# First layer norm: two tiles' roots as one pair, and the order of the two halves of the first low part

**Profile.** How to read it: one execution, slowest core, us unless ns; L and a number is a source line. 1 busy time by engine, 2 the same in 40 slices (tenths; PEclk the granted TensorE clock), 3 DMA queues, 4 the chain that set the end, 5 groups by cost and what they waited for, 6 DMA issues and landing times.

```text
span 1233.9 us, 14608 instructions
## 1 busy us (share of the span) xinstructions
PE 1190.5 (96%) x5842; PEld 991.0 (80%) x5842; DVE 758.4 (61%) x1061; ACT 503.6 (41%) x724; POOL 87.3 (7%) x121
## 2 busy tenths in 40 slices
PE   6999999999999999999999999999999999999992
PEld 6888888778888888888888888888788888778881
DVE  5332358875766756747657657544355436878887
ACT  5322234453433532443444335412315124578861
POOL 3000000000000000000000000000001012432222
PEclk9999999999999999999999999999999999999995
DMA  5221032242043142231421420412331301000001
GB/s 209 103 103 69 1 116 83 76 141 99 35 171 103 40 165 69 94 114 66 137 103 35 171 103 35 171 69 103 131 118 75 137 1 69 25 11 18 18 2 35
DMA packets 16675, 105.45 MB, mean 85 GB/s; under 512 B 2480, under 2 KB 2656, under 8 KB 4832
## 3 DMA queue, kind: packets, MB, share of 16 engines
q1 hardware_dynamic: 16320, 104.50, 23.5%
q0 software_dynamic: 288, 0.02, 0.1%
HBM read 102.38 MB, written 2.11 MB: 85 GB/s over the span
## 4 chain that ended last, share of the span: by engine, by line
PE 89%; DVE 5%; POOL 2%; issue 2%; ACT 1%; DMA 0%; POOLq 0%; ACTq 0%; DVEq 0%
PE psum L1756 54%; PE psum L1926 23%; PE psum L2178 3%; PE psum L1879 2%; PE psum L2161 2%; PE psum L2129 1%; PE psum L1766 1%; DVE stat L994 1%; PE psum L2130 1%; PE psum L2140 1%; PE psum L2083 1%; POOL xff L589 0%; POOL slot L591 0%; POOL xff L587 0%; PE psum L2136 0%
## 5 line engine op out<-in xcount | busy, mean ns | idle before, releaser
L1756 PE MATMUL psum<-slot,xT 128*128 128x512 f32 x1776 | 450.3, 391 | 0.9 <-issue 0.9
L1756 PEld LDWEIGHTS psum<-slot,xT 128*128 128x128 f32 x1776 | 332.4, 188 | 69.5 <-issue 1.3
L1756 PE MATMUL psum<-xT,slot 128*128 128x512 f32 (+1 forms) x768 | 172.8, 384 | 0.6 <-POOL slot L533 0.6
L1926 PE MATMUL psum<-slot,qT 128*128 128x512 f32 x680 | 163.7, 392 | 2.3 <-DVE slot L1164 1.3
L1756 PEld LDWEIGHTS psum<-xT,slot 128*128 128x128 f32 x768 | 140.1, 188 | 29.0 <-POOL slot L533 1.0
L1926 PEld LDWEIGHTS psum<-slot,qT 128*128 128x128 f32 x680 | 126.5, 188 | 28.9 <-issue 3.3
L1926 PE MATMUL psum<-slot,qs 128*128 128x512 f32 x504 | 118.4, 389 | 0.0
L714 ACT CAST slot<-slot_raw 128x2048 fp32r<-128x2048 f32 x39 | 74.8, 1919 | 100.2 <-PE psum L1756 55.9
L1926 PEld LDWEIGHTS psum<-slot,qs 128*128 128x128 f32 x504 | 94.5, 188 | 19.6
L1756 PE MATMUL psum<-xslot,xT 128*128 128x512 f32 x240 | 93.5, 389 | 0.0
L1164 DVE TENSOR_TENSOR slot<-slot_raw,slot 128x2048 fp32r<-128x2048 f32 x39 | 89.0, 2286 | 4.8 <-ACT slot L714 3.6
(11 more groups left out here) (257 smaller groups left out, 1447.8 us busy)
## 6 DMA issues: line engine op xcount, KB each, us to landing
slot_raw<-in_keys_dram SPq DMA_DIRECT2D x25, 1024.0 KB, 4.8
slot_raw<-in_values_dram SPq DMA_DIRECT2D x17, 1024.0 KB, 4.8
xslot_raw<-in_values_dram SPq DMA_DIRECT2D x15, 1024.0 KB, 4.8
xslot_raw<-in_keys_dram SPq DMA_DIRECT2D x7, 1024.0 KB, 4.8
xres<-in_x_dram SPq DMA_DIRECT2D x8, 512.0 KB, 4.4
raw<-in_wq_dram SPq DMA_DIRECT2D x4, 1024.0 KB, 6.9
raw<-in_wk_dram SPq DMA_DIRECT2D x4, 1024.0 KB, 4.7
raw<-in_wv_dram SPq DMA_DIRECT2D x4, 1024.0 KB, 4.7
```

The source lines that it names most:

```text
L1756: ins = nc.tensor.matmul(dst, st(a), mov(c), start=first and n == 0, stop=last and n == 2, skip_group_check=shared)
L1926: ins = nc.tensor.matmul(psum[:, bank0 + m, :], q_part(f, a, c, m), half_rows(k_buf(g, (K_LO if b else K_HI)[f]), c), start=first and b == ...
```

**Starting point.**

| what | value |
|---|---|
| median of three runs | 1236.09 us |
| profiled execution, its own time | 1235.76 us |
| its span in the trace | 1233.9 us |
| TensorE matmul busy | 1190.5 us (96%) |
| VectorE, ScalarE, GpSimd busy | 758.4, 503.6, 87.3 us |
| chain that ended last | TensorE 89%, VectorE 5%, GpSimd 2%, issue 2%, ScalarE 1% |
| granted TensorE clock, each stretch from 0 to 120 us | 1.00 |
| TensorE matmul busy, 14 to 20 us and 20 to 120 us | 5.25 of 6.00 us, 100.00 of 100.00 us |
| ScalarE normalises tiles 0, 1, 2, 3 from | 8.30, 10.31, 14.17, 16.16 us |
| GpSimd's half of the low part (L513) | from 16.21 us, 2.40 us long |
| TensorE's first matmul that reads that half (L1756) | 19.43 us |

**Computes.**

```python
def _layernorm(x, axis=-1, eps=1e-05):
    m = jnp.mean(x, axis=axis, keepdims=True)
    v = jnp.var(x, axis=axis, keepdims=True)
    return (x - m) / jnp.sqrt(v + eps)

q = jnp.einsum('bsd,ed->bse', x, wq)      # x here is _layernorm(x); k_new, v_new alike
...
x = x + _L0_xattn_ref(_layernorm(x), mask, ctx_2048, ctx_2048, wq, wk, wv, wo)
x = x + _L0_attn_ref(_layernorm(x), Wq, bq, Wk, bk, Wv, bv)
x = x + _L0_ffn_ref(_layernorm(x), ...)
```

**Patch.** On GpSimd, `shift` runs for tiles 0 and 1 only. Then GpSimd waits for all four variances, makes the roots of tiles 2 and 3 with one pow, and waits, for its half of the low part, on VectorE's half (piece_lo) instead of on the rounded piece (piece_hi). On VectorE, the Newton step and the shift of tiles 2 and 3 are done as five operations on pairs, between the rounding of the piece and VectorE's half of its low part.

```diff
@@ gpsimd
             pool.wait_ge(consts_ready, 2)
-            for t in range(NT):
+            for t in range(2):
                 shift(t, t)
-
-            pool.wait_ge(piece_hi, 1)
+            pool.wait_ge(ln_var, NT)
+            nc.gpsimd.tensor_tensor(rs0[:, 2:4], var[:, 2:4], power[:], ALU.pow).then_inc(ln_pow, 2)
+            pool.wait_ge(ln_pow, NT)
+
+            pool.wait_ge(piece_lo, 1)
             half = slice(P, 2 * P)
             nc.gpsimd.tensor_tensor(wcols(0)[:, 1, :, half], raw_cols[:, :, half], wcols(0)[:, 0, :, half].bitcast(F32),
                                     ALU.subtract).then_inc(half_ready, 1)
@@ vector
             V.tensor_copy(slot[:, 0, 0, :], raw[:, 0, :]).then_inc(piece_hi, 1)
+            dve.wait_ge(ln_pow, NT)
+            a, b, c = (rsq[:, 2:4, m] for m in range(3))
+            chain.link(V.tensor_tensor(a, rs0[:, 2:4], var[:, 2:4], ALU.mult))
+            chain.link(V.tensor_tensor(a, a, rs0[:, 2:4], ALU.mult))
+            chain.link(V.tensor_scalar(b, a, -0.5, 1.5, ALU.mult, ALU.add))
+            chain.link(V.tensor_tensor(c, b, rs0[:, 2:4], ALU.mult))
+            V.scalar_tensor_tensor(out=a, in0=mv[:, 2:4, 0], scalar=-1.0, in1=c, op0=ALU.mult,
+                                   op1=ALU.mult).then_inc(ln_ready, 2)
             dve.wait_ge(piece_hi, 1)
             half = slice(0, P)
             V.tensor_tensor(wcols(0)[:, 1, :, half], raw_cols[:, :, half], wcols(0)[:, 0, :, half].bitcast(F32),
```

**Forecast.** The prediction took TensorE to bound the kernel, its first projection matmul being released by a VectorE chain. It added a 1.4 us later start to 1236.1 us, giving 1237.5 us, range 1236.4 to 1238.3 us.

**After the run.** The edit hardly moved the run time (+0.15%).

| | before | after |
|---|---|---|
| median of 12 runs each | 1237.42 us (1235.85 to 1238.96) | 1238.95 us (1238.74 to 1239.70) |
| ratio | | 1.0015, 95% interval 1.0008 to 1.0022 |
| profiled execution, its own time | 1235.76 us | 1239.66 us |
| its span in the trace | 1233.9 us | 1237.9 us |
| first projection matmul in the trace | 14.75 us | 16.25 us |

The changed kernel is slower by 0.15% (by 0.12% if the two medians are divided). The times of the kernel before fall into two groups: of its 12 runs four lie at 1235.85 to 1236.09 us and eight at 1237.31 to 1238.96 us. The forecast started from 1236.1 us, and the profile of before is of a run of the lower group. Of the changed kernel's 12 runs nine lie at 1238.74 to 1239.07 us and three at 1239.66 to 1239.70 us, and its profile is of a run like these three. So the two traces differ by 4.0 us, and the medians by 1.5 us.

The account below looks back on a forecast made before the run.

Parts of the forecast that it names:

- What bounds the start, and what is put into it: VectorE chain before TensorE's first projection matmul at 14.75 us: a wait and five operations inserted there delay it 1.4 us.
- The pow is held under the cast: GpSimd's paired pow beside VectorE's cast: starts about 11.1 us, ends between 12.4 and 12.8 us; alone a pow takes 0.55 us.
- Five operations at 0.20 us apart, 1.0 us: VectorE, between cast and low part: five chained pair operations about 0.20 us apart take 1.0 us.
- Nothing gained off the path: Earlier shifts of tiles 2 and 3 and GpSimd's earlier half save no time, since TensorE does not wait for them.
- At full granted clock, so a delay of that first matmul is carried one for one: TensorE from the first projection matmul to 60 us: no wait, full clock, so the 1.4 us delay persists whole.
- weight pieces slipping out of step: Further on in the kernel: the way to a larger loss, which no wait in the profile rows suggested; no size given.
- Starting from 1236.1 us: Whole kernel before the change: its time taken as 1236.1 us, to which the 1.4 us delay was added.
- A later wait absorbs the delay: Strongest rival: a later TensorE wait on something unmoved, such as a landing, absorbs the delay; 1236.1 us, no separate chance.

**Why the prediction was wrong, point by point.**

**Main cause.** The change puts a wait for GpSimd and five small operations into the VectorE chain that releases TensorE's first projection matmul, and TensorE starts 1.50 us late (16.25 against 14.75 us). With TensorE kept at work by fillers (transposes of the identity that nobody reads), so that its rate is the same in both, the changed kernel takes 1237.51 us and the kernel before 1236.09 us: the late start costs 1.42 us for good. Beyond that, the changed kernel begins its projection with TensorE at half rate in its trace, and none of its 12 runs comes near the time at full rate. Fillers ahead of and in the gap before the projection take this away, which is worth another 1.44 us by the medians (1238.95 against 1237.51 us; the two were not run side by side, but the lower group of the kernel before lay at 1235.85 to 1236.09 us beside the one and at 1235.83 to 1236.20 us beside the other). The gap is longer than before (2.65 against 1.57 us in the traces).

**What bounds the start, and what is put into it: right.** The forecast took the chain of the cast, VectorE's half of the low part and two low parts of xT as what releases TensorE, and expected a delay of 1.4 us. It was 1.50 us in the traces, and 1.42 us in time between the two kernels with fillers.

**The pow is held under the cast: right.** It expected the end of the pow at 12.4 to 12.8 us. The pow on pairs took 1.52 us beside VectorE's cast and ended at about 12.74 us; the four later pows of that shape in the kernel before take 0.70 to 0.71 us each. The Trainium skill, "GPSIMD Engine Reference", Key points, says that GpSimd shares its SBUF interfaces with VectorE and contends with VectorE operations in a two-port mode or with two SBUF inputs. The traces agree, in both directions: with GpSimd's half released among the pair operations, one VectorE operation on 128x2 took 2.21 us in place of 0.17 us.

**Five operations at 0.20 us apart, 1.0 us: right.** They took 0.95 us, and with the wait for the pow taken away (VectorE's half moved ahead of them, GpSimd's behind them) the kernel ran 1236.91 us: 0.82 us over the filled kernel before for the operations, and 0.60 us under the filled changed kernel for the wait.

**Nothing gained off the path: right.** Tiles 2 and 3 get their shifts together at about 13.8 us, and TensorE has no use for them before 18.1 us. GpSimd's half starts at 15.09 in place of 16.21 us, and nothing waits for it.

**"At full granted clock, so a delay of that first matmul is carried one for one": the step that failed.** The sum had no term for TensorE's rate in the projection's first 5 us, which it took as given; that term is 1.44 us by the medians and 2.27 us in the traces. In the changed kernel the eight transposes of tile 2 take 1.71 us in place of 0.88 us, and TensorE is 3.77 us late at the end of that stretch, not 1.50. The forecast knew only one way to a larger loss, weight pieces slipping out of step, and that did not happen.

What a gap can do is shown by the runs. With fillers ahead and in the gap the transposes take 0.87 us and all ten runs lie at 1237.31 to 1237.81 us. With the same fillers ahead and none in the gap they take 1.71 us at a granted clock of 0.50 (1.2 GHz), and the ten runs lie at 1238.92 to 1240.41 us. There TensorE had been at 1.00 before it went idle. This fits the Trainium skill, "TensorE: Matmul & The Clock Gate", Part 1, where the idle state is the throttled one and activity releases it. That gap was 3.52 us long; in another filled variant, with VectorE's half moved ahead of the pair operations, an idle 2.83 us was followed by a clock of 0.51.

In the changed kernel's own trace the gap did not lower the clock, since TensorE was at half rate before it too: the eight weight loads of tile 1 take 1.57 us, against 1.33 us in the kernel before, which rises to full rate among them, and 0.86 us at full rate throughout. Up to there TensorE does the same work in both kernels, and 24 of all 56 runs of the kernel before (12, and 25 and 19 beside the experiments) lie in its lower group, yet none of the changed kernel's 12 lies near 1237.5 us. So in some of these 12 the clock had probably risen and was lost again in the gap; this is argued, as only one was profiled. Fillers in the gap without fillers ahead were not run, so how the 1.44 us divide between a late rise and a fall stays open. The profiled run is one of three that lost most: against the profiled run with fillers it is 2.35 us longer (1239.66 less 1237.31 us), just as its long run of matmuls starts 2.35 us later (29.12 less 26.77 us).

**Starting from 1236.1 us: failed too.** This, the median of the three runs that were known, is the lower group of the kernel before. Its 12 runs have a median of 1237.42 us, 1.33 us above the filled kernel before. So the measured difference of 1.53 us (1238.95 less 1237.42 us) is made of 1.42 us of late start, plus 1.44 us of slow stretch in the changed kernel, less 1.33 us that the median of the kernel before contains already. The three come from four medians and add up by construction, so the sum is no check of its own. This is why the measured 1238.95 us lies above the range, 1236.4 to 1238.3 us, while the difference of the medians (1.53 us) is near the forecast 1.4 us: that nearness is luck, as two terms that the forecast did not have, 1.44 and 1.33 us, nearly cancel. That the upper group of the kernel before is the same stretch at half rate rests on the fillers having removed it in ten of ten runs; no run of that group was profiled. The Trainium skill, same page and part, says that the number of slow matmuls at the start varies from run to run of one kernel, which is in line with two groups over 1.1 us apart.

**A later wait absorbs the delay, the rival named: did not happen.** The lag of 3.77 us at the long run of 600 matmuls is 3.88 us at the indirect store near the end.

**What to carry to other kernels.**

Work taken off a side engine and put on the engine whose chain releases TensorE is paid in full, even if each piece is 0.16 us; count the waits for the side engine too, and look at what that engine does beside the other's wide copies, since each can hold the other. Before a delay is carried "one for one" past an idle TensorE, ask whether its clock is up by then and whether a longer idle time lowers it, and compare the durations of the same matmuls in both traces. A spread of the times of before in two groups can be a sign of such a clock, and says that one profile shows only one of them.

**What the runs showed of the hardware.**

- The granted clock of a stretch can read 1.00 while TensorE runs at half rate. In the changed kernel the transposes of tile 2 (18.30 us, 1.71 us for eight) last exactly as long as in the run with fillers ahead and none in the gap, which shows 0.50 for them, yet its own row reads 1.00:

```profile
18.00:21.30 3.30, 3.30 (x18) 3.30 (x17) 1.33 (x2) 1.17 (x2) 0.00 (x0) 1.00 0.81 285
```

  The kernel before's trace also reads 1.00 from 0 us on, while the eight weight loads of its first transposes took 1.57 us, against 0.86 us for such a group after fillers. Early in a trace the duration of a known group of matmuls is the better witness.
- Keeping TensorE at work with transposes of the identity from 1.86 us on and through the gap narrowed the times of the kernel before from 1235.83 to 1238.95 us to 1235.90 to 1236.33 us.
- A wide GpSimd operation on two SBUF inputs (2.35 us) stretched a VectorE tensor_tensor or tensor_scalar on 128x2 to 2.21 us, but not VectorE's subtraction with one operand in psum: four of those took 2.47 us beside GpSimd's half in the changed kernel and 2.47 us beside GpSimd's small operations in the kernel before.
